# Full-precision products of a decoder kernel issued on halves of TensorE's columns

### What is the reference?

```python
# x, ctx: 128 sequences x 64 tokens x 128 features, float32
x = layernorm(x + attn(x))        # 2 heads; causal linear attention on softmax features (omega),
                                  # Wo, gamma/beta norm, relu(h @ W1 + b1) @ W2 + b2 (hidden 512)
x = layernorm(x + retention(x, ctx))   # scores = (q @ k.T) * decay mask, causal; scores @ (ctx @ Wv)
x = layernorm(x + ffn(x))         # a recurrent cell over the sequences:
#   c = sigmoid(xt@wf.T + c@uf.T + bf) * c + sigmoid(xt@wi.T + c@ui.T + bi) * tanh(xt@wc.T + c@uc.T + bc)
#   out = tanh(x @ wo.T + c_last @ uo.T + bo)
```

### Which lines change?

Each of the products named below is issued twice, once with the weights' columns 0 to 63 into PSUM partitions 0 to 63 and once with columns 64 to 127 into partitions 64 to 127, all 128 rows each time. The moving operand of the states, the second layer, the values, the retained values and the retention output stays as wide as it was. For both kinds of scores it is halved as well: only the 64x64 square of a sequence with itself is made, the two squares stand under each other in PSUM, and the two VectorE operations that mask them read each square twice (the mask zeroes the second copy) and write the same 128x128 weights as before. Transposes and split products keep the full width.

```diff
+        def both(of, n):
+            return of.rearrange("p (j n) -> p j n", j=n).unsqueeze(2).broadcast_to([P, n, 2, SEQ])
+        def masked(table, n):
+            return c(table).rearrange("p (s n) -> p s n", s=2).unsqueeze(1).broadcast_to([P, n, 2, SEQ])
...
             def gate_matmul(g, k):
-                return pe.matmul(gate(g, k), gate_u[:, g, :], state[:], start=False, stop=True, skip_group_check=True)
+                for half in HALVES:
+                    mm = pe.matmul(gate(g, k)[half, :], gate_u[:, g, half], state[:], start=False, stop=True,
+                                   skip_group_check=True)
+                return mm
...
             def retention_output(b):
                 for t in range(T):
-                    mm = pe.matmul(ROUT[:, t * P:(t + 1) * P], ret_w[:, t, :], rv[:, t, :], start=True, stop=True)
+                    for half in HALVES:
+                        mm = pe.matmul(ROUT[half, t * P:(t + 1) * P], ret_w[:, t, half], rv[:, t, :], start=True, stop=True)
...
             def attention_scores0(b):   # attention_scores1 in the same way
-                    at = (0 * HEADS + h) * P
-                    mm = pe.matmul(ASC[:, at:at + P], featT[:, 0, (HEADS + h) * P:(HEADS + h + 1) * P],
-                                   featT[:, 0, h * P:(h + 1) * P], start=True, stop=True)
+                    at = (0 * HEADS + h) * SEQ
+                    for half in HALVES:
+                        mm = pe.matmul(ASC[half, at:at + SEQ], featT[:, 0, (HEADS + h) * P:(HEADS + h + 1) * P][:, half],
+                                       featT[:, 0, h * P:(h + 1) * P][:, half], start=True, stop=True)
...
             def retained_values(b):
                 for t in range(T):
-                    mm = pe.matmul(V[:, t * P:(t + 1) * P], ctxT[:, t * P:(t + 1) * P], w("rv"), start=True, stop=True)
+                    for half in HALVES:
+                        mm = pe.matmul(V[half, t * P:(t + 1) * P], ctxT[:, t * P:(t + 1) * P][:, half], w("rv"),
+                                       start=True, stop=True)
...
             def attend0(b):   # attend1 in the same way
-                    mm = pe.matmul(NUM[0][:, h * VW:(h + 1) * VW], attn_w[:, 0, h * P:(h + 1) * P],
-                                   values[:, 0, h, :], start=True, stop=True)
+                    for half in HALVES:
+                        mm = pe.matmul(NUM[0][half, h * VW:(h + 1) * VW], attn_w[:, 0, h * P:(h + 1) * P][:, half],
+                                       values[:, 0, h, :], start=True, stop=True)
...
             def second_layer0(b):   # second_layer1 in the same way, f in (2, 3)
                 for f in (0, 1):
                     for t in range(T):
-                        mm = pe.matmul(Y[:, t * P:(t + 1) * P], hidden[:, f, t * P:(t + 1) * P], w("w2")[:, f * P:(f + 1) * P],
-                                       start=(f == 0 and t == 0), stop=(f == FC - 1), skip_group_check=True)
+                        for half in HALVES:
+                            mm = pe.matmul(Y[half, t * P:(t + 1) * P], hidden[:, f, t * P:(t + 1) * P][:, half],
+                                           w("w2")[:, f * P:(f + 1) * P], start=(f == 0 and t == 0), stop=(f == FC - 1),
+                                           skip_group_check=True)
...
             def retention_scores(b):
-                    mm = pe.matmul(RSC[:, r], kT[:, r], qT[:, r], start=True, stop=True)
+                    for half in HALVES:
+                        mm = pe.matmul(RSC[half, t * SEQ:(t + 1) * SEQ], kT[:, r][:, half], qT[:, r][:, half],
+                                       start=True, stop=True)
...
             def mask_scores(b):
-                dve.tensor_tensor(attn_w[:].rearrange("p t (h n) -> p (t h) n", h=HEADS),
-                                  ASC[:].rearrange("p (j n) -> p j n", j=T * HEADS),
-                                  c("causal").unsqueeze(1).broadcast_to([P, T * HEADS, P]), ALU.mult).then_inc(aw_v, 1)
+                dve.tensor_tensor(attn_w[:].rearrange("p t (h s n) -> p (t h) s n", h=HEADS, s=2),
+                                  both(ASC[:, 0:T * HEADS * SEQ], T * HEADS), masked("causal", T * HEADS), ALU.mult).then_inc(aw_v, 1)
...
             def decay_scores(b):
-                dve.tensor_tensor(ret_w[:], RSC[:, 0:BT].rearrange("p (t n) -> p t n", t=T),
-                                  c("decay").unsqueeze(1).broadcast_to([P, T, P]), ALU.mult).then_inc(rw_v, 1)
+                dve.tensor_tensor(ret_w[:].rearrange("p t (s n) -> p t s n", s=2),
+                                  both(RSC[:, 0:T * SEQ], T), masked("decay", T), ALU.mult).then_inc(rw_v, 1)
```

More of the change, by code:

```diff
@@ L558, in attention_scores1 @@
                 for h in range(HEADS):
-                    at = (1 * HEADS + h) * P
-                    mm = pe.matmul(ASC[:, at:at + P], featT[:, 1, (HEADS + h) * P:(HEADS + h + 1) * P],
-                                   featT[:, 1, h * P:(h + 1) * P], start=True, stop=True)
+                    at = (1 * HEADS + h) * SEQ
+                    for half in HALVES:
+                        mm = pe.matmul(ASC[half, at:at + SEQ], featT[:, 1, (HEADS + h) * P:(HEADS + h + 1) * P][:, half],
+                                       featT[:, 1, h * P:(h + 1) * P][:, half], start=True, stop=True)
                 mm.then_inc(asc1_mm, 1)
@@ L599, in attend1 @@
                 for h in range(HEADS):
-                    mm = pe.matmul(NUM[1][:, h * VW:(h + 1) * VW], attn_w[:, 1, h * P:(h + 1) * P],
-                                   values[:, 1, h, :], start=True, stop=True)
+                    for half in HALVES:
+                        mm = pe.matmul(NUM[1][half, h * VW:(h + 1) * VW], attn_w[:, 1, h * P:(h + 1) * P][:, half],
+                                       values[:, 1, h, :], start=True, stop=True)
                 mm.then_inc(num1_mm, 1)
```

### What does the profiler show before the change?

The page is one execution under the profiler, slowest core; times in us unless marked ns, Lnnn a source line. Parts: engine busy times, 40 slices in busy tenths (PEclk is TensorE's granted clock), DMA queues, the critical chain, the costliest instruction groups (busy, mean ns, idle before and its releaser), DMA issues.

```text
span 555.1 us, 13895 instructions
## 1 busy us (share of the span) xinstructions
PE 534.9 (96%) x4126; PEld 500.0 (90%) x4126; DVE 462.7 (83%) x1851; ACT 441.4 (80%) x1392; POOL 323.5 (58%) x586
## 2 busy tenths in 40 slices
PE   8999999999999999999999999999999999999990
PEld 6788999999999999999999999999999999988880
DVE  3589888988888888888898888888888798863697
ACT  4587888888888888888888888888778887763497
POOL 1145666656666665566665666666546664772286
PEclk9999999999999999999999999999999999999996
DMA  5111111011111111111101110110100110100034
GB/s 189 48 39 48 31 40 36 19 35 38 38 38 38 38 38 38 38 31 36 36 16 32 38 38 28 47 38 28 48 26 24 31 58 1 28 13 2 11 127 166
DMA packets 21635, 23.48 MB, mean 42 GB/s; under 512 B 2401, under 2 KB 19426, under 8 KB 21474
## 3 DMA queue, kind: packets, MB, share of 16 engines
q1 hardware_dynamic: 21602, 23.08, 13.3%
HBM read 18.88 MB, written 4.19 MB: 42 GB/s over the span
## 4 chain that ended last, share of the span: by engine, by line
PE 84%; DVE 6%; ACT 3%; DMA 2%; issue 1%; POOL 1%; SPq 0%; POOLq 0%; DVEq 0%
PE gate_banks L409 13%; PE bank L403 8%; PE bank L404 7%; PE bank L405 7%; PE bank L701 5%; PE bank L667 5%; PE gate_banks L684 4%; PE bank L719 3%; PE banks L593 3%; PE banks L711 3%; PE banks L560 3%; PE bank L531 2%; PE bank L539 2%; PE banks L567 2%; PE banks L552 2%; PE banks L600 2%
## 5 line engine op out<-in xcount | busy, mean ns | idle before, releaser
L409 PE MATMUL gate_banks<-state,gate_u 128*128 128x64 f32 x768 | 101.3, 267 | 0.3 <-DVE state L2136 0.3
L409 PEld LDWEIGHTS gate_banks<-state,gate_u 128*128 128x128 f32 x768 | 96.7, 191 | 3.8 <-DVE state L2084 1.9
L1977 DVE TENSOR_SCALAR x<-bank,mv,rstd 128x128 f32<-128x128 f32 x128 | 44.1, 402 | 2.3 <-POOL rstd L2922 1.6
L2934 POOL TENSOR_TENSOR x_lo<-x1T,x_hi 128x256 fp32r<-128x256 f32 x32 | 23.6, 739 | 36.0 <-ACT x1T L1369 33.2
L403 PE MATMUL bank<-sw_hi,x_lo 128*128 128x512 f32 x96 | 41.6, 434 | 0.0
L2946 POOL TENSOR_TENSOR x_lo<-x2T_all,x_hi 128x256 fp32r<-128x256 f32 x32 | 23.6, 738 | 28.3 <-ACT x_hi L1399 24.1
L403 PE MATMUL bank<-n_hi,sw_lo 128*128 128x256 f32 x128 | 39.1, 305 | 0.0
L404 PE MATMUL bank<-sw_lo,x_hi 128*128 128x512 f32 x96 | 38.1, 397 | 0.0
L405 PE MATMUL bank<-sw_hi,x_hi 128*128 128x512 f32 x96 | 38.0, 396 | 0.0
L405 PE MATMUL bank<-n_hi,sw_hi 128*128 128x256 f32 x128 | 35.8, 280 | 0.0
L404 PE MATMUL bank<-n_lo,sw_hi 128*128 128x256 f32 x128 | 35.7, 279 | 0.0
(11 more groups left out here) (228 smaller groups left out, 1981.5 us busy)
## 6 DMA issues: line engine op xcount, KB each, us to landing
xT<-x_cols SPq DMA_DIRECT2D x32, 128.0 KB, 2.1
x_attn<-x_rows SPq DMA_DIRECT2D x32, 128.0 KB, 2.0
x_mlp<-x_rows SPq DMA_DIRECT2D x32, 128.0 KB, 2.1
ctxT<-ctx_cols SPq DMA_DIRECT2D x32, 128.0 KB, 2.1
out<-x_all SPq DMA_DIRECT2D x14, 256.0 KB, 2.0
wts<-weights SPq DMA_DIRECT2D x1, 1285.0 KB, 7.2
out<-x_all SPq DMA_DIRECT2D x4, 128.0 KB, 1.7
con<-consts SPq DMA_DIRECT2D x1, 320.0 KB, 4.5
```

The source lines that it names most:

```text
L409: return pe.matmul(gate(g, k), gate_u[:, g, :], state[:], start=False, stop=True, skip_group_check=True)
L1977: ins = dve.tensor_scalar(dst[:, t, :], src[t] if isinstance(src, list) else src[:, t, :], mv[n][:, t, 0:1], rstd[n][:, t:t + 1], ALU.subt ...
L2934: pool.tensor_tensor(x1_lo[:], x1T[:], x1_hi[:].bitcast(F32), ALU.subtract).then_inc(x1lo_p, 1)
```

### What were the times without the change?

| | before |
|---|---|
| median of 3 runs | 557.36 us (555.7 to 558.33) |
| profiled execution | 556.94 us, span 555.1 us |
| granted TensorE clock, mean | 0.991 |
| PE busy (matmul) | 534.9 us, 96%, 4126 |
| PEld busy (weight loads) | 500.0 us, 90%, 4126 |
| DVE (VectorE) | 462.7 us, 83% |
| ACT (ScalarE) | 441.4 us, 80% |
| POOL (GpSimd) | 323.5 us, 58% |
| one block in mid-kernel, 286.47 to 301.49 us | PE 15.02, PEld 14.45, DVE 13.27, ACT 12.76, POOL 9.26 us busy |
| longest waits of PE, whole kernel | 1.5, 1.4, 1.2, 0.4, 0.3 us |

### What happened to the run time?

Slower: a run takes 3.6% more time than it did.

| | before | after |
|---|---|---|
| median of 4 runs | 557.79 us (555.7 to 558.33) | 578.49 us (575.63 to 579.49) |
| ratio | | 1.0361, interval 1.032 to 1.0401 |
| block in mid-kernel | 15.02 us | 15.68 us |

What follows compares the result with a forecast made beforehand. TensorE was taken to bound the kernel at 15.02 us a block; -1.1 - 0.65 + 1.3 - 0.2 = -0.65 us at best, taken as -0.35, or -11 us over 32 blocks: 546 us, range 515 to 610.

Steps and rivals of the forecast that it cites:

- TensorE bounds the kernel: Where the change acts: TensorE has work for all 15.02 us of a block, with waits of a few tenths.
- The column halves run side by side: All products on halves: the two halves overlap as row halves do, so 32 passes with 128 moving columns keep their time.
- What the halves gain: Per block: 24 state passes from 0.10 to about 0.055 us (-1.1), 12 score passes from 0.11 to 0.055 (-0.65).
- What a change of width costs: 16 changes a block between full and half array, estimated at 0.08 us each warm, +1.3 us.
- What full precision already paid: Where full precision gives way to split products: some 0.2 us a block of the change cost is paid already.
- The room below VectorE: VectorE comes next with 13.27 of 15.02 us, so a block can lose about 1.7 us before another engine takes over.
- The way to the other side that was named: Halves run one after another: 32 wide passes cost 0.11 us more each, 3.5 us a block; slower given 0.34.

### Why was the prediction wrong?

The forecast was 546 us, 2% faster, with 515 to 610 as its range; the kernel took 578.49 us, 3.6% slower. The time lies in the range, the direction was wrong.

**Main cause.** Each change between half-width and full-width products costs TensorE about 0.16 us, and the kernel makes 16 such changes a block, 2.6 us, against a gain of about 1.95 us from the halves. This is shown: with the same products only put in another order, so that 10 changes a block are left, the kernel took 560.5 us instead of 578.5, though that order by itself makes the unchanged kernel slower (564.8 instead of 557.4 us). With 20 of the 68 added passes taken away and all 16 changes kept it still took 577.9 us; with 32 taken away and 12 changes kept it took 560.6. In the trace a run of halves that gains nothing by itself takes 1.69 us between its neighbours instead of 1.36, 0.33 for its two borders. At a border the weight-load path stands idle, for 0.07 to 0.17 us, and the first load behind it no longer runs ahead of its matmul.

**TensorE bounds the kernel.** Right. It is busy all through the 15.68 us of a block after the change as it was through the 15.02 before. Its longest waits, 1.5, 1.4 and 1.2 us in the kernel before where the forecast read a few tenths, lie outside these blocks. The 21 blocks of the main loop with 0.66 us more each make 14 of the 20.7 us; the others, which the pipeline's filling and emptying makes uneven, make the rest.

**The column halves run side by side.** Right, argued from row halves alone. The two halves of a pair start 0.007 us apart, and eight half passes with 129 columns take 0.44 us, about as long as four full ones (0.45). One after another they would take twice that: at the end of the kernel a full-precision pass with 512 moving columns takes 0.43 us to the next, which is 0.11 for 128. The Trainium skill, TensorEngine Tiling (Array Packing), section Key Properties, says that tiles load and multiply in parallel; the trace agrees.

**What the halves gain.** Nearly right: 1.75 us a block was forecast, from the load-bound state passes (a state group now takes 0.40 us instead of 0.61 to the next) and the scores that stream half the columns. The runs give 1.95 to 2.0 by the difference of two orders. One reason is that the forecast took 0.10 us for the spacing of the full state passes, the mean over a group; only the first two start closer, 0.06, and the others 0.11 apart.

**What a change of width costs.** Here it failed. The count of 16 was right, the price was not: 0.08 us was forecast and 0.16 to 0.17 measured. The only sample, at the start of the kernel where passes are spaced twice as far, was the first gap in a group of row halves: 0.38 - 0.22 = 0.16 us too long, halved to 0.08. That gap is not the price of a border. In the kernel before, the next row halves follow other row halves, with no change of width between them, after a wait for a DMA, and their first gap is 6.24 - 5.87 = 0.37 us all the same:

```profile
5.87 0.58 PE L452 MATMUL bank<-wts 64*128 64x128 f32 x1 [1.18 <-DMA wts<-weights]
6.24 0.42 PE L452 MATMUL bank<-wts 64*128 64x128 f32 x1
```

So the first gap is long wherever the first load did not run ahead of its matmul. At a border in mid-kernel that part is 0.04 to 0.05 us. The forecast left out the rest: 0.09 to 0.10 us more ahead of the first pass on halves, and 0.1 us or more again where full width comes back. That 0.16 without the halving equals the measured price is a coincidence, as it is the size of something else; the sum with it would have been -1.75 + 16 * 0.16 = +0.8 us a block, on the right side. The Trainium skill, TensorEngine Tiling (Array Packing), section Key Properties, says that changing the tiling mode, as against the tile, drains the engine. The trace agrees: a gap at each border, and 0.007 us between the two column halves themselves.

**What full precision already paid.** Also wrong, smaller: 0.2 us a block was taken off because a split product behind a full-precision one started slowly before. Behind the retention output the first split product still takes 0.23 us to the next, against 0.21 before, so this cost stays and the change is paid beside it.

**The room below VectorE**, put at 1.7 us a block, never mattered: it is busy 13.15 of the 15.68 us.

**The way to the other side that was named**, halves one after another at about 670 us, did not happen. The one that did, dearer changes of width, was in the sum with a single size and no range of its own.

### What carries over to other kernels?

Before putting narrow products on column halves, count the borders between half-width and full-width products in TensorE's order, not the products: here a border costs 0.16 to 0.17 us. A group of three state products that stands alone gains no more than its two borders cost: from the product ahead of it to the second one behind it takes 1.14 us on halves and 1.12 at full width. The run of both attention scores and the retained values pays, 1.49 us instead of 1.58. Only runs of several groups pay, so products that gain nothing are worth converting where that joins two runs, and are harmful where they make a run of their own: once the other wide products were at full width, taking the second layer's first half and the retention output back as well saved 17 us (577.9 to 560.6). And before a gap is used as the price of something, look whether it also stands where that something is absent, and read a border on both of its sides.

### What did the runs show of the hardware?

- Full-precision matmuls on the two column halves overlap fully for 128 moving columns: sixteen half passes of the second layer take 0.87 us to the next group, 0.054 each, where a full pass takes 0.11. The halves of a pair start 0.007 us apart.
- Full-precision passes with 128 weight columns start 0.11 us apart within a group, behind its first two, even with one or 64 moving columns. With 64 weight columns and both halves, pairs of state passes start 0.06 us apart behind the first, twelve passes within 0.35 us. The Trainium skill, TensorE: Matmul & The Clock Gate, section LDWEIGHTS (loading the stationary operand), says that the load's time goes by columns; the trace agrees, 0.11 against 0.06.
- A border costs 0.16 to 0.17 us with the granted clock at 1.00: 0.33 for the two around the first part of the second layer, and 0.17 each when four are taken away (15.80 to 15.13 us a block).
- Where the weight load has not run ahead, the second pass of a group comes late too, with or without a change of width: 0.16 us late behind a wait at the start of the kernel, where passes are 0.21 apart, and 0.10 late (0.21 instead of 0.11) at the scores of the reordered kernel before.
- Putting TensorE's instructions in another order, with nothing else changed, cost the kernel before 1.1% (the interval is 1.0068 to 1.0159), some 0.15 of 0.26 us a block at the attention scores. There the operands are now ready from ScalarE only 0.05 us ahead of their load instead of 0.33. The cause of the other 0.11 is open.
